# Own logits from a pre-added pair of column sets, and a new order of four engines in the attention tile loop

## The diff under test

The own logits were eight matrix products with one column each (two per group of 128 pairs, one for even and one for odd columns, in two groups of four with an activation behind each). Now ScalarE scales the odd columns of x and VectorE adds the scaled even ones (`pair_x`), four products with a column of ones sum over the partitions, and one activation serves all. `extras` handles two tiles in one instruction. The `yT` product (`upper_rows_of_x`) moves behind the first `lower_rows`. The written order of the loop changes on all four engines.

```diff
-AHEAD = 3
...
+        pair_x = sb("pair_x", [P, H])
...
-        bH, bV, bTiny = bank[0:2], bank[2:4], bank[4:6]
+        bH, bV = bank[0:2], bank[2:4]
...
+        pair_ready = sem("pair_ready")
...
+        own_psum = bank[5][:, 0:HT]
...
-                for t in range(AHEAD):
-                    mark_absent(t)
-                for t in range(NT):
-                    if t < NT - 1:
-                        scale_h(t)
-                    if t + AHEAD < NT:
-                        mark_absent(t + AHEAD)
-                    weigh_high(t)
+                mark_absent(0)
+                mark_absent(1)
+                scale_h(0)
+                mark_absent(2)
+                weigh_high(0)
+                mark_absent(3)
+                scale_h(1)
+                weigh_high(1)
+                mark_absent(4)
+                scale_h(2)
+                mark_absent(5)
+                weigh_high(2)
+                scale_h(3)
+                weigh_high(3)
+                mark_absent(6)
+                scale_h(4)
+                weigh_high(4)
+                mark_absent(7)
+                scale_h(5)
+                weigh_high(5)
+                scale_h(6)
+                weigh_high(6)
+                weigh_high(7)
                 add_gates()
...
-                def own_logits(k):
-                    c = slice(2 * k, 2 * k + 2)
-                    act.wait_ge(c_in_psum, k + 1)
-                    act.activation(own_logit[:, c], bTiny[k][:, 0:2], ACT.Prelu, scale=ALPHA, alpha=1.0 / ALPHA)\
+                def own_logits():
+                    act.wait_ge(c_in_psum, 1)
+                    act.activation(own_logit[:], own_psum, ACT.Prelu, scale=ALPHA, alpha=1.0 / ALPHA)\
                        .then_inc(own_logit_ready, 1)
...
                 def round_high(t):
...
+                act.wait_ge(x_loaded, 16)
+                act.wait_ge(nwa_ready, 1)
+                act.activation(pair_x[:], xT[:, 1:N:2], ACT.Identity, scale=nwa[:, 1:2]).then_inc(pair_ready, 1)
                 row_logits(0)
-                own_logits(0)
                 act.wait_ge(const_ready, 6)
                 round_high(0)
-                copy_h(0)
+                own_logits()
+                row_logits(1)
                 round_high(1)
                 exponentials(0)
-                own_logits(1)
-                row_logits(1)
+                copy_h(0)
+                exponentials(1)
                 round_high(2)
-                exponentials(1)
                 round_high(3)
+                exponentials(2)
+                round_high(4)
+                exponentials(3)
+                round_high(5)
                 copy_h(1)
-                exponentials(2)
-                for t in range(HT - 1, NT):
-                    if t + 1 < NT:
-                        round_high(t + 1)
-                    exponentials(t)
+                exponentials(4)
+                round_high(6)
+                exponentials(5)
+                round_high(7)
+                exponentials(6)
+                exponentials(7)
...
                 dve.tensor_copy(nwa[:], nwa_psum).then_inc(nwa_ready, 1)
+                dve.wait_ge(x_loaded, 16)
+                dve.wait_ge(nwa_ready, 1)
+                dve.wait_ge(pair_ready, 1)
+                dve.scalar_tensor_tensor(out=pair_x[:], in0=xT[:, 0:N:2], scalar=nwa[:, 0:1], in1=pair_x[:],
+                                         op0=ALU.mult, op1=ALU.add).then_inc(pair_ready, 1)
                 def own_column(t):
...
                     dve.wait_ge(deg_ready, t + 1)
-                    dve.wait_ge(own_logit_ready, t % HT // 2 + 1)
+                    dve.wait_ge(own_logit_ready, 1)
                     dve.tensor_scalar(nlogit[:, t, H:H + 1], deg[:, t:t + 1], -LIFT,
...
-                def extras(t):
-                    c = slice(t, t + 1)
-                    dve.wait_ge(deg_ready, t + 1)
-                    dve.tensor_scalar(extra[:, c], deg[:, c], 1.0 - H, deg[:, c], ALU.mult, ALU.max)\
-                       .then_inc(extra_ready, 1)
+                def extras(k):
+                    c = slice(2 * k, 2 * k + 2)
+                    dve.wait_ge(deg_ready, 2 * k + 2)
+                    dve.scalar_tensor_tensor(out=extra[:, c], in0=deg[:, c], scalar=1.0 - H, in1=deg[:, c],
+                                             op0=ALU.mult, op1=ALU.max).then_inc(extra_ready, 2)
                 def totals(t):
...
                 logits(0)
+                own_column(1)
                 extras(0)
-                own_column(1)
                 logits(1)
                 totals(0)
-                extras(1)
                 invert(0)
-                mark_empty(0)
-                own_column(2)
-                extras(2)
-                logits(2)
                 totals(1)
                 invert(1)
+                shared_weights(0, 2)
+                own_column(2)
+                logits(2)
+                weigh_low(0)
+                mark_empty(0)
                 own_column(3)
-                shared_weights(0, 2)
+                extras(1)
                 logits(3)
-                extras(3)
                 totals(2)
-                mark_empty(1)
-                weigh_low(0)
+                weigh_low(1)
+                own_column(4)
                 invert(2)
-                own_column(4)
-                extras(4)
                 logits(4)
                 totals(3)
-                weigh_low(1)
+                mark_empty(1)
+                invert(3)
                 own_column(5)
-                invert(3)
-                extras(5)
+                shared_weights(2, 2)
+                extras(2)
                 logits(5)
+                weigh_low(2)
                 totals(4)
-                shared_weights(2, 2)
+                weigh_low(3)
+                invert(4)
                 own_column(6)
-                invert(4)
-                weigh_low(2)
+                mark_empty(2)
                 logits(6)
...
                 invert(5)
-                extras(6)
+                extras(3)
                 logits(7)
                 totals(6)
-                mark_empty(2)
                 invert(6)
-                extras(7)
-                weigh_low(3)
                 shared_weights(4, 3)
...
                 invert(7)
+                scale_last_h()
                 weigh_low(4)
-                scale_last_h()
                 weigh_low(5)
                 weigh_low(6)
-                shared_weights(7, 1)
                 def first_statistics(u, p):
...
                         first_aggregate(0, 0)
+                        shared_weights(7, 1)
                         first_statistics(0, 1)
-                        weigh_low(7)
                         copy_all_empty()
...
                         first_aggregate(0, 1)
+                        weigh_low(7)
                     dve.wait_ge(yrs_ready[u], 1)
...
-                def shared_logits(k):
-                    for q in range(2 * k, 2 * k + 2):
-                        for a in range(2):
-                            i = pe.matmul(bTiny[k][:, q % 2:q % 2 + 1], xT[:, 2 * q * P + a:2 * (q + 1) * P:2],
-                                          nwa[:, a:a + 1], start=(q % 2 == 0 and a == 0), stop=True,
-                                          skip_group_check=True)
+                def shared_logits():
+                    pe.wait_ge(pair_ready, 2)
+                    for q in range(HT):
+                        i = pe.matmul(own_psum[:, q:q + 1], pair_x[:, q * P:(q + 1) * P], ones[:, 0:1],
+                                      start=q == 0, stop=True, skip_group_check=True)
                     i.then_inc(c_in_psum, 1)
...
                 def others(half):
...
+                def lower_rows_of_x():
+                    pe.wait_ge(ws1_ready, 1)
+                    for t in range(HT):
+                        pe.matmul(y0(t), xT[:, t * P:(t + 1) * P], ws1[:], start=(t % 2 == 0), stop=False,
+                                  skip_group_check=True)
+                def upper_rows_of_x():
+                    pe.matmul(yT_psum[:], ws1[:], xT[:, H:N], start=True, stop=False)
                 pe.wait_ge(nwa_ready, 1)
                 first_rows(0)
-                shared_logits(0)
                 others(0)
-                shared_logits(1)
+                shared_logits()
                 first_rows(1)
                 others(1)
-                pe.wait_ge(ws1_ready, 1)
-                for t in range(HT):
-                    pe.matmul(y0(t), xT[:, t * P:(t + 1) * P], ws1[:], start=(t % 2 == 0), stop=False,
-                              skip_group_check=True)
-                pe.wait_ge(own_logit_ready, 2)
-                pe.matmul(yT_psum[:], ws1[:], xT[:, H:N], start=True, stop=False)
+                lower_rows_of_x()
                 def lower_rows(t):
...
                 lower_rows(0)
+                upper_rows_of_x()
                 upper_rows_high(0)
+                lower_rows(1)
```

(27 more changed lines are left out.)

## The program it belongs to

```python
h = x @ others_weight                          # x: (8, 1024, 128)
u1, u2 = h @ att_weight[:128, 0], h @ att_weight[128:, 0]
e = u1[:, idx1] + u2[:, idx2]                  # flat pairs (2m, 2m+1), indices m // n or m % n
e = jnp.where(e >= 0, e, 0.1 * e)
att = softmax(jnp.where(adj > 0, e, -9e15), axis=1)
x1 = layernorm(x + att @ h + x @ self_weight)
# then a gated recurrent step, 5 times, h starting at x1:
m = adj @ h                                    # in_matrix and out_matrix are both adj
z = sigmoid([m, m] @ w3.T + b3 + u3(h)); r = sigmoid([m, m] @ w4.T + b4 + u3(h))
hv = tanh([m, m] @ w5.T + b5 + u5(r * h)); h = (1 - z) * h + z * hv
out = layernorm(x1 + h)
```

## Baseline

| | |
|---|---|
| median of 3 executions | 117.29 us (116.72 to 117.74) |
| profiled execution, its own time and its span | 117.17 us, 115.4 us (slowest of 8 cores) |
| busy in the span: PE, DVE, ACT, POOL | 93%, 60%, 57%, 45% |
| PE busy in 15 to 18, 18 to 21, 21 to 24, 24 to 27 us | 2.66, 2.82, 3.00, 3.00 us |
| ACT busy in the same stretches | 2.33, 3.00, 2.57, 1.30 us |
| granted TensorE clock, 0 to 36 us | 1.00 of full speed |
| first adjacency copy by ACT | starts at 9.80 us |
| `copy_h(0)` on ACT; first exponential on ACT | 0.60 us at 10.73; 0.71 us at 11.86 |
| first `hs` tile on POOL; its products on PE | 13.57 to 13.94 us; start at 15.02 us |
| last `lower_rows` on PE; first adjacency product of the recurrent part | starts at 25.43 us; at 28.48 us |
| `invert_deviation(0, 0)`'s `yrs` on DVE; first `hN_hi` on DVE | at 27.58 us; 27.80 to 28.19 us |

### Profiler output for the unedited kernel

One profiled execution on the slowest core, in us unless ns is written; L12 is line 12 of the kernel. 1 busy time (PEld: TensorE's weight loads), 2 busy tenths in 40 slices (PEclk: granted clock), 3 DMA queues, 4 the chain that ended last, 5 costly groups with the idle time before them and its releaser, 6 DMA issues.

```text
span 115.4 us, 1689 instructions; the slowest of 8 cores (114.7 to 115.4 us)
## 1 busy us (share of the span) xinstructions
PE 107.9 (93%) x526; PEld 84.9 (74%) x526; DVE 69.5 (60%) x219; ACT 65.4 (57%) x143; POOL 52.5 (45%) x79
## 2 busy tenths in 40 slices
PE   5999998999999999999999999999999999999900
PEld 3559786998788877887777877778877788775800
DVE  0202798999872578524797328776158962347980
ACT  4007979872876877313865228682257832464980
POOL 4013549969646442950408801259304199536000
PEclk9999999999999999999999999999999999999996
DMA  2999999970000000000000000000000000000013
GB/s 60 202 306 298 342 304 386 407 282 38 0 3 0 6 0 0 0 0 0 0 0 3 6 0 0 0 0 0 0 0 0 0 0 6 0 0 0 0 45 137
DMA packets 3464, 8.16 MB, mean 71 GB/s; under 512 B 512, under 2 KB 1024, under 8 KB 3456
## 3 DMA queue, kind: packets, MB, share of 16 engines
q1 hardware_dynamic: 3312, 7.93, 21.4%
q10 hardware_dynamic: 144, 0.13, 0.3%
HBM read 5.44 MB, written 0.52 MB: 52 GB/s over the span
## 4 chain that ended last, share of the span: by engine, by line
PE 85%; ACT 5%; DVE 3%; issue 3%; POOL 1%; DVEq 0%; POOLq 0%
PE bank L1051 32%; PE bank L1064 6%; PE bank L1060 6%; PE bank L1061 6%; PE bank L933 5%; PE bank L984 5%; PE bank L1121 4%; PE bank L1070 2%; PE bank L1072 2%; PE bank L1079 2%; PE bank L1000 2%; PE bank L1109 2%; PE bank L1105 2%; PE bank L1104 2%; PE bank L1004 2%
## 5 line engine op out<-in xcount | busy, mean ns | idle before, releaser
L1051 PE MATMUL bank<-adjT,hN_hi 128*128 128x512 f32 x80 | 23.7, 396 | 0.0
L1051 PE MATMUL bank<-adjT,hN_lo 128*128 128x512 f32 x80 | 22.8, 399 | 0.0
L394 POOL TENSOR_TENSOR adj_in<-adj_in,hT 128x512 f32<-128x512 f32 x6 | 7.8, 1292 | 27.0 <-ACT adj_in L524 27.0
L1051 PEld LDWEIGHTS bank<-adjT,hN_hi 128*128 128x128 f32 x80 | 14.9, 188 | 3.3
L1051 PEld LDWEIGHTS bank<-adjT,hN_lo 128*128 128x128 f32 x80 | 14.7, 188 | 3.0
L793 DVE TENSOR_TENSOR m_lo<-bank,m_hi 128x512 fp32r<-128x512 f32 x10 | 6.9, 689 | 12.0 <-ACT m_hi L510 12.0
L510 ACT ACTIVATE m_hi<-bank 128x512 fp32r<-128x512 f32 x10 | 6.0, 598 | 13.3 <-PE bank L1051 13.3
L1060 PE MATMUL bank<-m_hi,gate_hi 128*128 128x512 f32 x29 | 12.6, 433 | 0.0
L1064 PE MATMUL bank<-m_lo,gate_hi 128*128 128x512 f32 x29 | 11.6, 401 | 0.0
L1061 PE MATMUL bank<-m_hi,gate_lo 128*128 128x512 f32 x29 | 11.4, 394 | 0.0
L389 POOL TENSOR_TENSOR hT_lo<-hT,hT_hi 128x512 fp32r<-128x512 f32 x8 | 10.3, 1292 | 0.7
(11 more groups left out here) (142 smaller groups left out, 224.0 us busy)
## 6 DMA issues: line engine op xcount, KB each, us to landing
adj_in<-adj_turned SPq DMA_DIRECT2D x8, 512.0 KB, 11.6
adjT<-adj_in SPq DMA_DIRECT2D x8, 256.0 KB, 7.9
xT<-x_turned SPq DMA_DIRECT2D x1, 512.0 KB, 5.2
gate_in<-gate_w SPq DMA_DIRECT2D x1, 512.0 KB, 8.5
out<-adj_in SPq DMA_DIRECT2D x1, 256.0 KB, 2.3
head_in<-head SPq DMA_DIRECT2D x1, 128.0 KB, 5.1
out<-adj_in SPq DMA_DIRECT2D x1, 128.0 KB, 1.8
out<-adj_in ACTq DMA_DIRECT2D x1, 128.0 KB, 2.6
```

Of the source, the lines that this page charges most:

```text
L394: pool.tensor_tensor(rest[u], rest[u], before(n)[u][:], ALU.mult).then_inc(rest_ready[u], 1)
L1051: i = pe.matmul(bM[o][:], part[k][:, q, :], adjT[:, k * HT + q, cols(o)], start=(first and part is parts[0] and q == 0), stop=(last and pa ...
```

## Expected

TensorE, busy 93% of the span, was taken as the bound. +0.9 us for the late start and moved product, less 0.5 us for the wait, less about 0.3 us for VectorE, gave +0.1 us: 117.4 us, range 116.3 to 118.5 us.

## On the chip

Change in run time: +0.96%.

The changed kernel takes 118.13 us (median of 14, 117.5 to 118.65) where the kernel before takes 117.07 us (median of 14 timed beside it). The ratio is 1.0096, with a 95% interval of 1.0072 to 1.0120: 1% slower. It isn't one late core that does it. In these executions the median of the eight cores' spans is 115.7 us; for the kernel before it is 114.65 us (in the executions of before that ran beside the first four experiments). The profiled execution of before was one of its longer ones (median core 115.2 us), so differences between the two traces look smaller than the difference in time.

What follows compares the result with a forecast made beforehand.

Steps and rivals of the forecast that it cites:

- Head of the kernel: Ahead of the loop: second adjacency copy and first exponential start late, and the moved product is paid in the loop; +0.9 us.
- TensorE's wait of 0.52 us: In the loop: GpSimd's new order puts the weighted tile ahead of the mask that held it, giving back about 0.5 us.
- A leaner VectorE order behind the loop: Behind the tile loop: VectorE's leaner order saves about 0.3 us.
- Later exponentials: In the loop on ScalarE: they slip too, since the fourth now stands behind the fifth copy; no size given.
- strongest slower way: In the loop: ScalarE's chain becomes the bound, its last exponential a us later, no filler left for TensorE; 118.6 us.
- The rest of the kernel: The recurrent steps: claimed unchanged.
- the 1% bound: Whole kernel: chances faster by over 1% 0.16, within 1% 0.65, slower by over 1% 0.19.

Runs made afterwards that it cites:

- the first four experiments: Kernel before with the own logits alone changed (1.001); changed kernel with the product (1.0088), ScalarE's order (1.0105), or VectorE's and TensorE's orders (1.0118) put back.
- the first tiles' orders put back: Changed kernel with the orders of before restored only up to the third tile, on ScalarE, VectorE and GpSimd at once: 118.77 us, ratio 1.0101.

## Looking back

### Why the time came out inside the range, but for another reason than the sum gave

The main cause of the 1% loss is the new written order of the tile loop on ScalarE and on VectorE (with TensorE's), to a lesser part on GpSimd: it finishes old tiles ahead of starting new ones, so the chain of logits, exponential, total and scaled tile runs about 1 us later, and TensorE, which before had a backlog, now waits for the scaled tiles. (Each source tile goes round this chain: VectorE makes the logits, ScalarE the exponential, VectorE the total and its inverse, GpSimd the tile of h scaled by it, and TensorE multiplies.) The kernel before with the new own logits alone took 116.93 us (1.001 times the time before). With ScalarE's order alone left new it took 1.0076 times, with VectorE's and TensorE's alone left new 1.0113 times, with GpSimd's alone added 1.0022 times; with all of them it is 1.0096. The interval of the 1.0022 includes 1, so that GpSimd's order costs anything in the time is not shown, though the first adjacency product came 0.71 us later with it. The costs don't add up, since the orders hold the same chain at the same places: ScalarE's and VectorE's each make the third logits late (15.16 and 15.52 us against 14.15 us), and GpSimd's and VectorE's each stretch the time from the fourth to the eighth (6.49 and 6.66 us against 5.94 us). For the same reason putting one back in the changed kernel gave nothing: 1.0105 with ScalarE's, 1.0118 with VectorE's and TensorE's, 1.0103 with GpSimd's put back. The upper self-weight product, moved behind the first tile's in the change, isn't the cause: with it put back alone the ratio was 1.0088, and in the kernels with ScalarE's order alone, or VectorE's and TensorE's alone, left new, where it stayed moved, TensorE still waited behind it for what the other engines make.

Where the time goes is read from the timelines of all eight cores, as medians. Against the kernel with the own logits alone, the changed kernel has its fourth logits 0.96 us later (16.57 against 15.61 us), takes 0.48 us more from the fourth to the eighth (6.42 against 5.94 us), and gets 0.48 us back from there to the first adjacency product (5.67 against 6.15 us). That sums to 0.96 us; the first adjacency product itself came 0.90 us later, and the median core's span was 1.05 us longer.

- **Head of the kernel, forecast +0.9 us: wrong in its mechanism.** I expected ScalarE to start its second copy of the adjacency 0.9 us late because the second row logits stand ahead of it, the first scaled tile near 15.0 us, and the moved product to be paid in the loop. ScalarE did wait 0.8 us for the second row logits, but the second copy started at 11.49 us on core 4 (11.52 us before) and the first scaled tile at 13.82 us (14.22 us before): there, in the kernel before, the same copy had waited for the copy of h and for the adjacency. As medians of eight cores the second copy came 0.26 us later (11.45 against 11.19 us) and the first scaled tile 0.25 us earlier (13.79 against 14.04 us). On core 1, from which the forecast was read, the numbers look right (copy at 12.05 us, scaled tile done at 14.76 us), but by luck: its first copy had already started 0.93 us later, waiting for the adjacency. TensorE's 1.5 us of idle time was real, and filling it hardly moved the time: with the product put back ahead of the loop the wait shrank by 0.86 us and the ratio was 1.0088, with the first adjacency product 0.04 us earlier. What the forecast didn't see is that such an idle time can be followed by a fall of the clock: on single cores of four traced variants the granted clock fell to 0.50 for 2 to 3 us behind an idle time of 1.85 to 2.89 us there, and the four longest executions of the changed kernel are the ones in which a core had a mean granted clock of 0.974 to 0.978. That it is the same fall in these is likely and not shown, since none of them was traced.
- **TensorE's wait of 0.52 us for a tile that GpSimd weighs (`g_hi`), forecast to be won: not won.** It had been read on core 1; in the same trace it was 0.81 us on core 7, about 0.2 us on five cores and absent on core 4. It went, but at that time TensorE's end was set by tiles that were still to come. The changed kernel has waits of its own: on core 4 the weight loads waited 0.25 and 0.32 us for two scaled tiles and 0.44 us for a low part.
- **A leaner VectorE order behind the loop, forecast -0.3 us: right in sign, and larger.** The stretch from the eighth logits to the first adjacency product fell by 0.5 us, in every kernel that kept VectorE's and TensorE's new orders (5.67 to 5.68 us, against 6.15 to 6.27 us in the others). Whether VectorE's order or TensorE's gives it isn't shown.
- **Later exponentials: named, but with no term in the sum. This is the step that failed.** "Later exponentials slip too" stood there without a number. The last exponential started at 23.79 us, against 22.41 us in the kernel with the own logits alone and 22.87 us in the trace of the kernel before (medians of eight cores). Of these 1.38 us the stretch behind gave 0.48 us back, and the 0.90 us left are the loss up to the first adjacency product. The forecast's strongest slower way, ScalarE's chain becoming the bound with its last exponential a microsecond late, is near what happened, though not ScalarE alone was the bound: it waited for VectorE's logits (0.59 us at the third tile on core 4). Priced at 118.6 us, it was 0.5 us too dear.
- **The rest of the kernel: right.** From the first adjacency product on both took 86.8 us.

So the time (118.13 us) fell inside 116.3 to 118.5 us and close to the 1% bound, while the point, 117.4 us, was 0.7 us short; the change itself was forecast at +0.1 us and came out at 1.1 us (118.13 against 117.07 us). That the range held is in part luck: the +0.9 us for a late head wasn't there, but nearly the same amount (0.96 us) was lost up to the fourth logits in another way. What pulled the sum too low is the 0.5 us counted as won, and the 0.48 us lost from the fourth to the eighth logits, which it doesn't have.

The Trainium skill (Perfetto Trace Analysis, "Optimization Strategy") says to look for gaps on the engine that is being optimized and to find what blocks it there. This case's traces agree only when the gap that is taken is one that the end hangs on: the largest gap on TensorE, the 1.51 us ahead of the loop's first products, gave back nothing clear of the spread when 0.86 us of it was filled, while the 0.50 and 0.59 us by which VectorE and ScalarE waited for each other stand in the chain that TensorE then waited for.

Three things stay open. VectorE waited 0.3 us (0.32 us on core 4 of the changed kernel) ahead of the instruction that makes the weights of the third and fourth tile, in every kernel with its new order, and the trace names no releaser. That wait stands between the fifth and the sixth logits, where the changed kernel takes 1.88 us and the kernel with the own logits alone 1.46 us (medians of eight cores), so it may be a good part of the 0.48 us lost from the fourth to the eighth. The moved product wasn't tried by itself in the old orders. And how far TensorE's order and VectorE's order cost apart wasn't tried: they were put back together, since TensorE's low-part products follow the order in which VectorE weighs them.

### What to carry to other kernels

When several engines hand tiles to each other in written order, ask of each engine's list how far ahead it starts new tiles before it finishes old ones, and follow one tile round the ring (logits, exponential, total, scaled tile) rather than adding up the waits of the busiest engine. An order that saves a visible wait can cost more by letting an instruction for a finished tile stand in front of the one that starts the next. If a reordering on several engines has made a kernel slower, putting one engine's list back may show nothing (here 1.0105, 1.0118 and 1.0103 against 1.0096, with intervals that overlap), so test the other way round: start from the old kernel and add one engine's list at a time.

### What the runs showed of the hardware that I had not expected

Small VectorE instructions cost here more by their dependence than by their size. A total, its inversion, the weight and the low part, each needing the one before it, started 0.27 to 0.30 us apart, though the inversion and the weight write one and two columns and are busy for only 0.16 to 0.18 us; two independent ones of that size started 0.11 us apart (14.80 and 14.91 us in the changed kernel). The program has each dependent one wait on a semaphore for the one before, and no run tells what of the 0.3 us is the semaphore's and what the engine's. Four of them in a row between two logits took 1.2 us (13.92 to 15.14 us in the kernel with the first tiles' orders put back), more than the logits themselves (0.75 us).

TensorE's granted clock can fall for some 3 us behind a gap. In the kernel with ScalarE's order alone left new, TensorE idled 1.85 us on core 1, began its products at 14.45 us, and had 0.50 of full speed (1.2 GHz) from 16 to 19 us, where the other cores, after 1.5 us, kept 2.4 GHz. With the gap at 0.65 us, in the kernel with the product put back, no traced core fell, and none of its five executions had a core with a mean clock below 0.982.
